# Division of weighted values moved ahead of the feed-forward's two subtract-and-scale passes, and their transposes moved from the first unit of a pass into the second

## The chip, the cores and the metric

The kernel runs on one core of one Trainium2 chip. The time is the device time of one execution in microseconds (us). A core has five engines that run their own instruction streams and meet only at semaphores: TensorE (PE, matmuls and transposes; its weight loads are listed apart as PEld), VectorE (DVE), ScalarE (ACT), GpSimd (POOL) and SyncE (SP, which issues the DMAs here).

## The reference

The input is 16 sequences of 128 tokens with 128 features. Three blocks follow one another, each with a residual and a layer norm: a linear attention, a cross attention, and a stack of six layers. Nearly all the time goes into the six layers, and the change lies in them. Each layer does this:

```python
for i in range(DEPTH):                      # DEPTH = 6
    x = attn_layer(shift_tokens(x), Wqkv[i], q_scale[i], k_scale[i], Wo[i]) + x
    x = ffn_layer(shift_tokens(x), ln_g[i], ln_b[i], W1[i], b1[i], W2[i], b2[i]) + x

def attn_layer(x, Wqkv, qs, ksc, Wo):       # 16 heads of 64
    q, k, v = split heads of x @ Wqkv
    q = l2norm(q) * qs;  k = l2norm(k) * ksc
    q, k = rotated by position
    sim = q k^T * 8, masked to a window of 32 tokens and the one before
    out = softmax(sim) @ v
    return out @ Wo

def ffn_layer(x, g, bln, W1, b1, W2, b2):   # inner width 341
    xn = (x - mu) / sqrt(var + 1e-05) * g + bln
    a, gate = split(xn @ W1 + b1)
    return a * gelu(gate) @ W2 + b2
```

`shift_tokens` takes the second half of the features from the token before.

## The kernel before

**Units and passes.** In the six layers the work is cut into units: one unit is one sequence and one half of the heads (8 of 16). A pass `p` is two sequences, so four units, `k` = 0 to 3. There are 48 passes (6 layers by 8 pairs of sequences), and two more that only drain the pipeline. A hardware loop runs over the passes; its body writes the four units out one after the other, for each engine by hand. There is no scheduler: each engine executes in exactly the order of its `body(p)`, and the semaphores say only how long an instruction waits.

**The pipeline of a unit.** Within the slot `k` the engines work on several units at once: unit `k` is projected and rotated, `k - 1` gets its transposes, similarities and maximum, `k - 2` its probabilities transposed and weighted values, `k - 3` its output transposed and projected with `Wo`. The tile `o3` holds the weighted values of a unit divided by the sum of its probabilities, and it is the DVE function `weigh` that makes it (a reciprocal at L1019, then a multiplication at L1022, 128x512 out of PSUM). PE turns it over in `transpose_o` (L1670), ACT copies it out in `take_oT` (L1278), and PE multiplies it with `Wo` in `project_wo` (L1679). `weigh` waits for `weighted_v3` on PE (L1662).

**The feed-forward of a pass.** It belongs to the pair of sequences two passes back and is threaded through the units. At the end of slot 3, DVE takes the statistics (L1043 to L1051) and POOL the inverse root (L660). In slot 0 DVE runs `ff_apply`: two instructions at L1058, one for each sequence, that subtract the mean and multiply by the inverse root, 128x128 each, into `lnx`. PE turns both over in `transpose_xf` (L1690), the last thing of slot 0 on PE. ACT copies them out twice in `take_xfT` (L1319 and L1320: full, and rounded to the high part), the last thing of slot 0 on ACT. In slot 1, behind everything else, PE runs the hidden layer, ACT loads the table of the Gelu (L1369) and runs it (L1325), and DVE multiplies the halves (L1066). In slot 2 PE projects down (L1710).

**What else is named below.** PE at the head of each slot: `transpose_o`, the first of three matmul groups for queries and keys, `project_qka` (L1591 to L1593), the mask `mask3` (L1626, which waits until DVE has subtracted the maximum of the unit before, L1011), and `transpose_qk` (L1616). Later in the slot: `transpose_p3` (L1649), `weighted_v3` and the similarities `sims3` (L1638). ACT: the squares of the projection (L1267), which both wait for `project_qka` and release the DVE rotation `rotate` (L988); the exponentials `exps3` (L1313); the copies of transposed queries and keys `take_T` (L1272) and of the transposed probabilities `take_pT3` (L1284). DVE: the rotation, the sums of squares (L996), the row maximum (L1005) and its subtraction (L1011).

On ACT slot 1 begins with `take_oT`, then the squares, then `exps3`. So on ACT the order across the border of slots 0 and 1 is L1319, L1320, L1278, L1267, L1313.

Of the kernel before, what the change touches and what calls it, by code (L numbers as in the profile page):

```python
# [133 lines left out]
def live(t, k, lag):  # L134
    return not isinstance(t, int) or 0 <= t * UPER + k - lag < PASSES * UPER


def live_ff(t, back):
    return not isinstance(t, int) or 0 <= t - back < PASSES
# [21 lines left out]
def build(nc, t, out):  # L161
    ctx = ExitStack()
    early = ExitStack()
    with ctx:
# [284 lines left out]
        def nu(at, back=0):  # L449
            return at.u + (UCREDIT + 1 - back)  # L450

        def nx(at, ahead):
            return at.beta + (ahead + 1)
# [321 lines left out]
        def _(dve):  # L775
# [208 lines left out]
            def rotate(at, ab, qk_bank, sq_done, add_done, rot_done):  # L984

                dve.wait_ge(sq_done, nu(at))
                dve.wait_ge(add_done, nu(at, 1))
                dve.tensor_tensor(rt[:, ab, :, :].rearrange("p c (a h d) -> p c a h d", h=HQ, d=DH),  # L988
                                  qk_bank.rearrange("p (a h d) -> p a h d", h=HQ, d=DH).unsqueeze(1)
                                  .to_broadcast([P, 2, 2, HQ, DH]),  # L990
                                  rot_tab[:, at_batch(at.layer, 1), :, :, :].rearrange("p o c a d -> p (o c) a d")
                                  .unsqueeze(3).to_broadcast([P, 2, 2, HQ, DH]), ALU.mult
                                  ).then_inc(rot_done, 1)

            def square_sums(at, ab):
                ins = dve.tensor_reduce(ssq[:, ab, :], sq[:, ab, :].rearrange("p (g d) -> p g d", d=DH),  # L996
                                        AX.X, ALU.add)
                if ab == 1:
                    ins.then_inc(u_ssq_raw, 1)
# [15 lines left out]
            def weigh(at):  # L1015

                dve.wait_ge(u_o_ps, nu(at))
                dve.wait_ge(u_o, nu(at, 1))
                dve.reciprocal(rd3[:, :, :].unsqueeze(3), O3[:, :, :, DH:DH + 1]).then_inc(u_rden, 1)  # L1019
                dve.wait_ge(u_rden, nu(at))  # L1020
                dve.wait_ge(u_oT_ps, nu(at, 1))
                dve.tensor_tensor(o3[:, :, :, :].rearrange("p r e d -> p e r d"), O3[:, :, :, 0:DH],  # L1022
                                  rd3[:, :, :].unsqueeze(3).to_broadcast([P, 2, PAIRS, DH]),
                                  ALU.mult).then_inc(u_o, 1)
# [44 lines left out]
            def body(p):  # L1069
                for k in range(UPER):  # L1070
                    if live(p, k, 0):
                        at = Unit(p, k)
                        rotate(at, 0, QKB[at.half], u_sqa, u_adda, u_rota)
                        dve.wait_ge(u_ssq, nu(at, 1))
                        square_sums(at, 0)
                        rotate(at, 1, QKB[1 - at.half], u_sqb, u_addb, u_rotb)
                        square_sums(at, 1)
                    if k == 0 and live_ff(p, 2):
                        ff_apply(Ff(p, 2))
                    if live(p, k, 2):  # L1080
                        weigh(Unit(p, k - 2))
                    if live(p, k, 1):
                        row_max3(Unit(p, k - 1))
                        less_max3(Unit(p, k - 1))
                    if k == 2 and live_ff(p, 2):
                        if live(p, k, 3):
                            dve.wait_ge(u_y_ps, nu(Unit(p, k - 3)))
                        residual_ff(Ff(p, 2))
                    if live(p, k, 3):
                        residual_wo(Unit(p, k - 3))  # L1090
                    if k == 3 and live_ff(p, 1):
                        ff_stats(Ff(p, 1))
                    if k == 1 and live_ff(p, 2):
                        for j in range(FB):
                            gated(Ff(p, 2), j)
# [290 lines left out]
        def _(pe):  # L1386
# [232 lines left out]
            def transpose_x3(slot, ps):  # L1619
                pe.transpose(ps, xin3[:, slot, :], ident[:, :]).then_inc(x3_ps, 1)  # L1620
# [46 lines left out]
            def transpose_o(at):  # L1667
                pe.wait_ge(u_o, nu(at))
                for r in range(PAIRS):
                    mm = pe.transpose(PT3[:, r * P:(r + 1) * P],  # L1670
                                      o3[:, r, :, :].rearrange("p e d -> p (e d)"), ident[:, :])
                mm.then_inc(u_oT_ps, 1)
# [11 lines left out]
            def transpose_xf(ff, at):  # L1684

                pe.wait_ge(ln_out, ff.n + LN_FF)
                if at is not None:
                    pe.wait_ge(u_v, nu(at))
                for j in range(PAIR):
                    mm = pe.transpose(QKB[0][:, j * P:(j + 1) * P], lnx[:, j, :], ident[:, :])  # L1690
                mm.then_inc(f_T, 1)
# [23 lines left out]
            def body(p):  # L1715
                for k in range(UPER):
                    at = Unit(p, k)
                    ffn = live_ff(p, 2)
                    ff = Ff(p, 2)
                    if at.half == 0 and live(p, k, 1):  # L1720
                        pe.wait_ge(x3_hi, nx(Unit(p, k - 1), 2))
                    if live(p, k, 3):
                        transpose_o(Unit(p, k - 3))
                    if live(p, k, 0):
                        if k == 0:
                            pe.wait_ge(wq_split, p + LPASS)
                        project_qka(at)
                    if live(p, k, 1):
                        mask3(Unit(p, k - 1))
                        if live(p, k, 4):  # L1730
                            pe.wait_ge(u_y, nu(Unit(p, k - 4)))
                        if ffn and k == 3:
                            pe.wait_ge(f_x, ff.n + FCREDIT)
                        transpose_qk(Unit(p, k - 1), 0, u_sca, u_ta_ps)
                    if live(p, k, 0):
                        if ffn and k == 1:
                            pe.wait_ge(f_xT, ff.n)
                        if ffn and k == 2:
                            pe.wait_ge(f_h, ff.n * FB + (1 - FB))
                        project_qkb(at)  # L1740
                    if live(p, k, 2):
                        transpose_p3(Unit(p, k - 2))
                    if live(p, k, 1):
                        pe.wait_ge(u_qkTa, nu(Unit(p, k - 1)))
                        transpose_qk(Unit(p, k - 1), 1, u_scb, u_tb_ps)
                    if live(p, k, 0):
                        project_v(at)
                    if live(p, k, 2):
                        if ffn and k == 2:
                            pe.wait_ge(f_h, ff.n * FB)  # L1750
                        weighted_v3(Unit(p, k - 2))
                    if live(p, k, 0) and at.half == 1:
                        pe.wait_ge(ld_xin[at.bpair], p * 32 + 64)
                        transpose_x3(at.bpair, PT3[:, 0:P])
                    if live(p, k, 1):
                        sims3(Unit(p, k - 1))
                    if ffn and k == 2:
                        if live(p, k, 4):
                            pe.wait_ge(u_y, nu(Unit(p, k - 4)))
                        if live(p, k, 1):  # L1760
                            pe.wait_ge(u_qkTb, nu(Unit(p, k - 1)))
                        down(ff)
                    if live(p, k, 3):
                        if k == 3:
                            pe.wait_ge(ld_wo, p * 16 + 16)
                        project_wo(Unit(p, k - 3))
                    if ffn and k == 0:
                        transpose_xf(ff, at if live(p, k, 0) else None)
                    if ffn and k == 1:
                        pe.wait_ge(w1_split, ff.layers)  # L1770
                        pe.wait_ge(f_split, ff.n)
                        if live(p, k, 0):
                            pe.wait_ge(u_v, nu(at))
                            pe.wait_ge(u_rotb, nu(at))
                        hidden(ff, 0)
                        if live(p, k, 2):
                            pe.wait_ge(u_o, nu(Unit(p, k - 2)))
                        hidden(ff, 1)
                        hidden(ff, 2)
# [80 lines left out]
```

## Time and profile before

| | us |
|---|---|
| median of 3 runs | 2116.55 |
| lowest and highest | 2116.48, 2120.02 |
| the profiled execution, its own time | 2114.24 |
| its span in the profile | 2112.2 |
| PE busy in the span | 1902.9 |
| DVE busy | 1535.5 |
| ACT busy | 1471.7 |
| POOL busy | 1165.1 |

All times in rows are counted from the start of the span. The stretch that the rows come from is the pass around 1001 to 1035 us, one of the third layer; the 48 passes lie between about 480 and 2080 us. A row of the timeline gives start and duration of one instruction, or of several alike merged. PE's ends are modelled, and instructions of one engine overlap in part: the start of the next one can lie ahead of the end of the one before.

### The profile page before, as it was taken

The page shows a single profiled execution, that of the slowest core. Times are in us where ns is not written, and L with a number is a line of the kernel's source. Part 1 is how long each engine was busy: PE and PEld are TensorE (multiplying, and loading weights), DVE is VectorE, ACT ScalarE, POOL GpSimd, SP SyncE. Part 2 cuts the span into 40 slices and gives each one's busy share as a digit, 9 for nine tenths or more (in the row PEclk, how much of TensorE's full clock was granted, in tenths as well). Part 3 has the DMA queues.
Part 4 walks back from the last instruction along what each step waited for, and adds up shares of the span by engine and source line. Part 5 has one row for each costly group of instructions (what it writes and reads, how often), then busy time and mean ns, then how long its engine had stood idle before and what let it go on. Part 6 is the DMA issues. An engine that isn't in the chain of part 4 may idle for free.

```text
span 2112.2 us, 94659 instructions
## 1 busy us (share of the span) xinstructions
PE 1902.9 (90%) x35512; PEld 1547.9 (73%) x35512; DVE 1535.5 (73%) x3057; ACT 1471.7 (70%) x3385; POOL 1165.1 (55%) x1208
## 2 busy tenths in 40 slices
PE   5699999278999999999999999999999999999993
PEld 3488888256777777777777777777777777777772
DVE  4544444766778778887878887887877888787874
ACT  1255555256787878878787887878778787878771
POOL 1011111365666666666666666666666666676661
PEclk8799999679999999999999999999999999999996
DMA  4000000022222232222222222222223222222220
GB/s 126 3 6 4 4 4 3 27 63 70 69 69 70 67 80 67 69 71 69 76 68 73 66 70 70 75 71 68 73 66 80 65 70 72 68 69 65 75 66 27
DMA packets 178533, 125.43 MB, mean 59 GB/s; under 512 B 67413, under 2 KB 177214, under 8 KB 178238
## 3 DMA queue, kind: packets, MB, share of 16 engines
q1 hardware_dynamic: 178494, 124.93, 23.1%
q8 instruction: 22, 0.36, 0.1%
q14 instruction: 17, 0.14, 0.0%
HBM read 24.66 MB, written 1.05 MB: 12 GB/s over the span
## 4 chain that ended last, share of the span: by engine, by line
PE 59%; issue 12%; DVE 12%; ACT 9%; POOL 1%; DVEq 1%; DMA 0%; ACTq 0%; POOLq 0%; SPq 0%
PE psum L1662 5%; PE psum L1638 5%; PE psum L1616 5%; PE psum L1679 5%; PE psum L1591 5%; PE psum L1593 4%; PE psum L1592 4%; PE psum L1649 4%; PE psum L1710 4%; PE psum L1670 3%; DVE rt L988 3%; DVE lnx L1058 3%; PE psum L1542 2%; PE psum L1549 2%; ACT sq L1267 2%
## 5 line engine op out<-in xcount | busy, mean ns | idle before, releaser
L708 POOL TENSOR_TENSOR ra<-rt 128x512 f32<-128x512 f32 x384 | 493.0, 1284 | 411.0 <-DVE rt L988 410.9
L988 DVE TENSOR_TENSOR rt<-psum,rot_tab 128x1024 f32<-128x1024 f32 x384 | 468.5, 1220 | 136.8 <-ACT sq L1267 136.8
L716 POOL TENSOR_TENSOR qks<-ra,rn 128x512 f32<-128x512 f32 x384 | 393.0, 1045 | 137.3 <-ACT rn L1308 137.3
L1591 PE MATMUL psum<-wh,xTh 128*128 (+1 forms) x576 | 278.8, 484 | 1.6 <-DVE rt L988 0.8
L996 DVE TENSOR_REDUCE ssq<-sq 128x8 f32<-128x512 f32 x384 | 259.6, 676 | 0.0
L1267 ACT ACTIVATE sq<-psum 128x512 f32<-128x512 f32 x384 | 230.4, 600 | 26.9 <-PE psum L1593 20.9
L1616 PE MATMUL psum<-ident,qks 128*128 128x128 f32 x1536 | 237.3, 277 | 0.9 <-POOL qks L716 0.9
L1272 ACT ACTIVATE qkT<-psum 128x512 f32<-128x512 f32 x384 | 230.9, 601 | 2.2 <-PE psum L1616 2.1
L1593 PE MATMUL psum<-wh,xTl 128*128 (+1 forms) x576 | 229.2, 398 | 0.0
L1679 PE MATMUL psum<-wo,oT 128*128 (+1 forms) x1536 | 219.8, 287 | 10.0 <-issue 3.5
L1592 PE MATMUL psum<-wl,xTh 128*128 (+1 forms) x576 | 227.4, 395 | 0.0
L1679 PEld LDWEIGHTS psum<-wo,oT 128*128 128x128 f32 x1536 | 188.3, 193 | 29.5 <-issue 24.7
L1662 PEld LDWEIGHTS psum<-vw,pT 64*32 64x32 f32 x12288 | 134.2, 105 | 71.1 <-issue 71.1
L1616 PEld LDWEIGHTS psum<-ident,qks 128*128 128x128 f32 x1536 | 172.9, 141 | 13.9 <-POOL qks L716 1.6
L1278 ACT ACTIVATE oT<-psum 128x512 f32<-128x512 f32 x192 | 115.1, 599 | 89.6 <-PE psum L1670 89.6
L1638 PE MATMUL psum<-qkT 64*32 64x64 f32 (+1 forms) x12288 | 162.5, 219 | 4.8 <-issue 4.8
L1662 PE MATMUL psum<-vw,pT 64*32 64x65 f32 x12288 | 165.4, 225 | 1.4 <-ACT pT L1284 1.3
L1649 PE MATMUL psum<-ident,pr 128*128 128x128 f32 x768 | 121.9, 281 | 42.1 <-ACT oT L1278 28.7
L1649 PEld LDWEIGHTS psum<-ident,pr 128*128 128x128 f32 x768 | 84.0, 140 | 98.2 <-issue 47.9
L1313 ACT ACTIVATE pr<-pr 128x512 f32<-128x512 f32 x192 | 120.2, 626 | 49.7 <-DVE pr L1011 49.7
L1638 PEld LDWEIGHTS psum<-qkT 64*32 64x32 f32 x12288 | 133.7, 105 | 17.2 <-issue 5.7
L670 POOL TENSOR_TENSOR pr<-pr,rden 128x312 f32<-128x312 f32 x64 | 45.3, 708 | 180.9 <-DVE rden L915 180.9
(158 smaller groups left out, 4077.0 us busy)
## 6 DMA issues: line engine op xcount, KB each, us to landing
vw<-v SPq DMA_DIRECT2D x1152, 65.0 KB, 2.0
vw<-v SPq DMA_DIRECT2D x384, 32.5 KB, 1.8
wst<-in_w_qkv_chunks SPq DMA_DIRECT2D x57, 192.0 KB, 2.4
xin<-x SPq DMA_DIRECT2D x100, 32.0 KB
xin<-x SPq DMA_DIRECT2D x100, 31.8 KB
wo<-in_w_o_chunks SPq DMA_DIRECT2D x48, 64.0 KB, 2.4
lnz<-x SPq DMA_DIRECT2D x96, 31.8 KB
wkv<-in_L_xattn_Wkv SPq DMA_DIRECT2D x1, 2048.0 KB, 10.6
```

What stands on the lines that cost most here:

```text
L708: pool.tensor_tensor(halves(ra[:, ab, :]), halves(rt[:, ab, 0, :]), halves(rt[:, ab, 1, :])[:, :, ::-1, :], ALU.add).then_inc(add_done, 1)
L716: pool.tensor_tensor(qks[:, ab, :].rearrange("p (g d) -> p g d", d=DH), ra[:, ab, :].rearrange("p (g d) -> p g d", d=DH), rn[:, ab, :].uns ...
L988: dve.tensor_tensor(rt[:, ab, :, :].rearrange("p c (a h d) -> p c a h d", h=HQ, d=DH), qk_bank.rearrange("p (a h d) -> p a h d", h=HQ, d=D ...
L1267: act.activation(sq[:, ab, :], qk_bank, ACT.Square).then_inc(sq_done, 1)
L1591: pe.matmul(ps, xh, whi, start=True, stop=False)
L1592: pe.matmul(ps, xh, wlo, start=False, stop=False)
L1593: return pe.matmul(ps, xl, whi, start=False, stop=True)
L1616: mm = pe.transpose(TB_[:, j * P:(j + 1) * P], qks[:, ab, j * P:(j + 1) * P], ident[:, :])
L1638: mm = pe.matmul(S3[w * WINDOW:(w + 1) * WINDOW, e, r, lo * WINDOW:2 * WINDOW], qkT[d, r // 2, r % 2, w * WINDOW:(w + 1) * WINDOW], qkT[d, ...
L1649: mm = pe.transpose(PT3[:, r * P:(r + 1) * P], pr[:, at.half, r, :], ident[:, :])
L1662: mm = pe.matmul(O3[w * WINDOW:(w + 1) * WINDOW, e, r, :], pT[j, 0, r, w * WINDOW:(w + 1) * WINDOW], vw[j, at.half, w, r, :], start=True, ...
L1679: mm = pe.matmul(TB_[:, 0:D], oT[:, 0, j, :], wo[:, at_batch(at.slot, 1), j, :].rearrange("p o n -> p (o n)"), start=(r == 0), stop=(r == ...
```

## The change

Two calls are written in another place. On DVE, in slot 0, `weigh` for the unit two back now comes ahead of `ff_apply`. On PE, `transpose_xf` no longer stands at the end of slot 0 but in slot 1, directly behind that slot's `transpose_o` and ahead of its `project_qka`. ACT, POOL and SP keep their order, and no instruction or wait is added or taken away.

```diff
@@ DVE, body(p) @@
                         square_sums(at, 1)
+                    if live(p, k, 2):
+                        weigh(Unit(p, k - 2))
                     if k == 0 and live_ff(p, 2):
                         ff_apply(Ff(p, 2))
-                    if live(p, k, 2):
-                        weigh(Unit(p, k - 2))
                     if live(p, k, 1):
                         row_max3(Unit(p, k - 1))
@@ PE, body(p) @@
                     if live(p, k, 3):
                         transpose_o(Unit(p, k - 3))
+                    if ffn and k == 1:
+                        transpose_xf(ff, Unit(p, 0) if live(p, 0, 0) else None)
                     if live(p, k, 0):
                         if k == 0:
...
                         project_wo(Unit(p, k - 3))
-                    if ffn and k == 0:
-                        transpose_xf(ff, at if live(p, k, 0) else None)
                     if ffn and k == 1:
                         pe.wait_ge(w1_split, ff.layers)
```

DVE in slot 0 of a pass, from the second rotation to the subtraction of the maximum (`rd` and `o` are the reciprocal and the divided values, `lnx` the normalised input of the feed-forward):

```order
 L988 TENSOR_TENSOR rt<-psum,rot_tab 128x1024
 L996 TENSOR_REDUCE ssq<-sq 128x8
+L1017 REGISTER_ALU
+L1018 REGISTER_ALU
+L1019 RECIPROCAL rd<-psum 128x8
+L1022 TENSOR_TENSOR o<-psum,rd 128x2x4x64
 L1056 REGISTER_ALU
 L1058 TENSOR_SCALAR lnx<-lnz,lnmv,lnrs 128x128 x2
-L1017 REGISTER_ALU
-L1018 REGISTER_ALU
-L1019 RECIPROCAL rd<-psum 128x8
-L1022 TENSOR_TENSOR o<-psum,rd 128x2x4x64
 L1005 TENSOR_REDUCE mx<-psum 128x8
```

The two of `weigh` now stand ahead of the two of `ff_apply`; the row maximum follows both, as before.

PE at the border of slots 0 and 1, from the last matmuls of `project_wo` to the first of `project_qka`:

```order
 L1679 ISA
 L1679 MATMUL psum<-wo,oT 128x128
+L1670 MATMUL psum<-ident,o 128x128 x4
 L1686 REGISTER_ALU
 L1690 MATMUL psum<-ident,lnx 128x128 x2
-L1670 MATMUL psum<-ident,o 128x128 x4
 L1591 ISA
 L1591 MATMUL psum<-wh,xTh 128x512
```

The two pairs of transposes change places: `o` goes first and `lnx` second, both still ahead of the projection.

ACT at the same border, the same before and after the change:

```order
L1319 ACTIVATE xfT<-psum,vec 128x256 [waits f_T]
L1320 ACTIVATE xfTh<-psum,vec 128x256
L1277 REGISTER_ALU [waits u_oT_ps]
L1278 ACTIVATE oT<-psum 128x512 [waits u_y_ps]
L1265 REGISTER_ALU
L1267 ACTIVATE sq<-psum 128x512 [waits u_ssq_raw,u_qka_ps]
L1313 ACTIVATE pr<-pr 128x512 [waits u_sub]
```

Here nothing moved: the copies of `lnx` (which wait for `f_T`, the semaphore of L1690) still stand ahead of the copy of the transposed `o`.

## Rows read from the trace of the kernel before

**Rows 1.** The page: busy time, share of the span and instructions of each engine.
```profile
PE 1902.9 (90%) x35512; PEld 1547.9 (73%) x35512; DVE 1535.5 (73%) x3057; ACT 1471.7 (70%) x3385; POOL 1165.1 (55%) x1208
```

**Rows 2.** Chain that ended last, in one pass: start us, us, what.
```profile
1015.18 0.70 DVE o L1022
...
1015.92 0.66 PE psum L1670 x4
...
1021.42 0.89 PE psum L1638 x37
...
1022.33 0.70 DVE mx L1005
...
1024.43 1.05 ACT L1369
...
1026.82 0.45 ACT sq L1267
...
1027.77 0.61 ACT oT L1278
...
1028.52 0.63 PE psum L1649 x4
```

**Rows 3.** Timeline of DVE: start us, us, instruction, [idle before <-releaser].
```profile
1013.84 1.18 DVE L1058 TENSOR_SCALAR lnx<-lnz,lnmv,lnrs 128x128 f32<-128x128 f32 x2
1014.95 0.20 DVE L1019 RECIPROCAL rd<-psum 128x8 f32<-128x8 f32 x1
1015.18 0.69 DVE L1022 TENSOR_TENSOR o<-psum,rd 128x512 f32<-128x512 f32 x1
1015.78 0.68 DVE L1005 TENSOR_REDUCE mx<-psum 128x8 f32<-128x512 f32 x1
1016.50 0.69 DVE L1011 TENSOR_TENSOR pr<-psum,mx 128x512 f32<-128x512 f32 x1
...
1017.95 1.23 DVE L988 TENSOR_TENSOR rt<-psum,rot_tab 128x1024 f32<-128x1024 f32 x1 [0.56 <-ACT sq L1267]
```

**Rows 4.** Timeline of PE in slots 0 and 1 of that pass.
```profile
1012.64 0.86 PE L1662 MATMUL psum<-vw,pT 64*32 64x65 f32 x64
...
1015.26 0.38 PE L1690 MATMUL psum<-ident,lnx 128*128 128x128 f32 x2
...
1017.25 0.39 PE L1626 MATMUL psum<-mask_bf,ident_bf 128*128 128x256 bf16 x2
...
1017.85 0.47 PE L1591 MATMUL psum<-wh,xTh 128*128 x1
...
1018.63 0.60 PE L1649 MATMUL psum<-ident,pr 128*128 128x128 f32 x4
1019.07 0.60 PE L1616 MATMUL psum<-ident,qks 128*128 128x128 f32 x4
```

**Rows 5.** Timeline of ACT at the border of slots 0 and 1.
```profile
1015.69 0.56 ACT L1319 ACTIVATE xfT<-psum,vec 128x256 f32<-128x256 f32 x1 [0.74 <-PE psum L1690]
1016.15 0.56 ACT L1320 ACTIVATE xfTh<-psum,vec 128x256 fp32r<-128x256 f32 x1
1016.70 0.60 ACT L1278 ACTIVATE oT<-psum 128x512 f32<-128x512 f32 x1
1017.32 0.60 ACT L1267 ACTIVATE sq<-psum 128x512 f32<-128x512 f32 x1
1017.81 0.62 ACT L1313 ACTIVATE pr<-pr 128x512 f32<-128x512 f32 x1
1018.33 0.59 ACT L1272 ACTIVATE qkT<-psum 128x512 f32<-128x512 f32 x1
```

**Rows 6.** Timeline of ACT in the pass that drains the pipeline.
```profile
2061.11 0.56 ACT L1320 ACTIVATE xfTh<-psum,vec 128x256 fp32r<-128x256 f32 x1
2061.56 0.59 ACT L1278 ACTIVATE oT<-psum 128x512 f32<-128x512 f32 x1
```

**Rows 7.** Waits: engine line waited for: us in total, times, longest us.
```profile
PE psum L1670 <- DVE o L1022: 12.6, 46, 0.5
```

## The prediction, made before the changed kernel was run

> **What bounds the kernel now.** I read the busy shares first: PE is the busiest engine at 90%, and DVE and ACT follow at 73% and 70% [rows 1]. No engine is full, so the order of work between them decides, and the view for that is the chain of work that ended last, in one pass [rows 2]. The reader is to see in it that the bound changes hands four times. At the end of slot 0 it is DVE: the division L1022 at 1015.18. Then PE, from the transposes of `o` at 1015.92 without a break through slot 1 to the similarities L1638, which end at 1022.31. Then DVE with the row maximum (1022.33) and, behind it, ACT with the exponentials, the Gelu's table load (1024.43), the squares of slot 2 (1026.82) and `take_oT` (1027.77). Then PE again, from 1028.52 on. A delay that reaches the row maximum of slot 1 therefore reaches PE in slot 2, and the next pass.
>
> The place of the change is the border of slots 0 and 1, so I laid the timelines of the three engines side by side [rows 3 to 5]. Three things end there within a tenth of a microsecond. PE waits for `o` (it does so 46 times, 12.6 us in all [rows 7], about 0.27 a time). ACT goes from L1320 into `take_oT` at 1016.70 and into the squares at 1017.32 with no gap. The mask L1626 starts at 1017.25, just behind the end of L1011 on DVE (1016.50 + 0.69 = 1017.19). A step that helps one of the three gains nothing unless it helps all.
>
> **DVE: the swap.** Nothing is added, so the pair's total stays. `weigh` can start where `ff_apply` starts now, 1013.84, since the weighted values on PE ended at 1012.64 + 0.86 = 1013.50 [rows 4]. Its reciprocal takes 0.23 to the next start (1014.95 to 1015.18), the division 0.60 (1015.18 to 1015.78) [rows 3]. So `o` starts at 14.07 and is done at 14.76 instead of 15.87 (I leave out the 10 in front from here), 1.11 earlier. `ff_apply` starts at 13.84 + 0.83 = 14.67 and is done 1.18 later, at 15.85 instead of 15.02: 0.83 later. The row maximum stays at 15.78, L1011 too, and so does the mask on PE at 17.25, which waits for L1011.
>
> The 0.60 deserves a look, because it is shorter than the instruction it follows: L1022 lasts 0.69 and the next starts 0.09 ahead of its end [rows 3]. The Trainium skill, page "VectorE: DVE Perf Modes", section "The DRAIN you can't avoid", says that the next instruction does not start until the pipe is empty; taken as the end in the profile, that would put `ff_apply` 0.09 later and the sum below 45 x 0.09 = 4 us higher. The rows contradict that reading, and I keep 0.60.
>
> **PE: the swap.** The transposes of `lnx` start at 1015.26 now, directly behind `project_wo` [rows 4], 0.24 after `lnx` was done. After the change the transposes of `o` take that place: `o` is done at 14.76, so its wait (46 times) is gone, and they run from 15.26 to about 15.7. Then PE waits for `lnx`. From the end of `o` to PE's start behind it there are 0.05 (15.87 to 15.92), so the transposes of `lnx` start at 15.85 + 0.05 = 15.90 and, at 0.38 for the two, or 0.44 from a standing start (four take 0.66 there and 0.60 elsewhere [rows 2, 4]), end at 16.28 to 16.34 instead of 15.64. The projection behind them starts at about 16.13 (four transposes took 0.42 to the next start, two take half) instead of 16.34: 0.2 earlier. That gain is lost at once at the mask, still held until 17.25.
>
> **ACT: the order that stays.** Here the cost arises. ACT's first copy of `lnx` starts 0.05 behind the transposes (15.64 to 15.69), so at 16.33 to 16.39, not 15.69: 0.64 to 0.70 later. The second follows 0.46 later. Then `take_oT`. Its start 0.55 behind L1320 is set by PE's transposes now (they end at 1016.58 [rows 2]); where these were done early the distance is 0.45 [rows 6]. After the change they are done early. The squares follow `take_oT` by a pitch of 0.48 to 0.52 (as L1313 and L1272 follow theirs [rows 5]); now they follow by 0.62, because they wait for the projection. So the squares start at 16.36 + 0.46 + 0.45 + 0.49 = 17.76, between 17.72 and 17.95 with every pitch at its other end (0.55 for the copy among them), instead of 17.32: **0.44 later, 0.40 to 0.63**. The slack on the way took 0.2 of the 0.66. `take_oT` itself could have run at about 15.75, but its data arrive while ACT's next instruction is a copy of `lnx`.
>
> **From the squares to the pass.** The rotation of slot 1 starts 0.03 behind the end of the squares (17.92 to 17.95 [rows 3, 5]), with DVE idle ahead of it, so DVE shifts by 0.44 and stays shifted. The exponentials follow the squares on ACT: they end at 18.43 + 0.44 = 18.87, and the transposes on PE, now at 18.63 [rows 4], start at 18.91: 0.28 later. The next ones on PE, at 19.07 now, wait for ACT's copy L1272, done at 18.92 + 0.44 = 19.36, so start at 19.40: 0.33 later. PE keeps 0.33 to the similarities, which end 0.33 later. The row maximum needs both: by DVE's own queue it had some 0.08 of slack, for its start is 0.69 behind that of the division where the free pitch is 0.60, so DVE gives 0.44 - 0.09 = 0.35 and PE 0.33. I take **0.36 per pass**, and from the ends of the shift 0.33 to 0.54. From there the chain of rows 2 has no slack (maximum, exponentials, table load, Gelu, squares, `take_oT`, PE): 0.36 arrives at 1028.52, and the pass is 0.36 longer. At that end PE is the bound again to the end of slot 0, and the same picture repeats.
>
> **Covers named.** `project_qkb` at 1017.85 writes the bank that L1320 reads; L1320 now ends at 16.71 and will end at 16.82 + 0.56 = 17.38, so 0.47 of slack is left (with it gone PE would be later by what is missing). POOL's split of the high part is as much later, and its result is needed only by the hidden layer behind 1022. The SP queue waits for nothing that moved: its loads follow `u_v`, `u_y` and `x3_ps`.
>
> **Sum.** 48 passes have a feed-forward. The first starts behind the weights' first split, and the last two have no rotation in slot 1 to hold up. 45 are left: 45 x 0.36 = 16.2 us. By the profiled execution's own time that is 2114.24 + 16.2 = 2130.4; the median lies 2.3 above that execution, a tenth of a per cent, so 2116.55 + 16.2 = **2132.8**. The ends 0.33 and 0.54 give 2131.4 and 2140.9; with a fifth of a microsecond of hidden slack that I did not find, 0.16 a pass, 2123.8.
>
> **Rivals.**
> (a) The whole delay of the transposes reaches the pass: 0.66, because no slack of ACT or at the row maximum is real (PE's ends are modelled). 45 x 0.66 = 29.7, 2146. For it: DVE is nearly without idle time in slot 1. Against: both pitches are seen, 0.62 against some 0.49 at the squares. 6%.
> (b) It is faster. One mechanism: the mask is not bound by L1011 but by PE's own chain, as the chain view draws it (L1670 straight into the projection). Then the 0.2 by which the projection starts earlier counts, and it does from the point where the squares are no later than now, that is, if ACT can take `oT` ahead of the copies of `lnx` or these start 0.4 earlier than I think. 45 x 0.2 = 9 us, 2107.5. Against: ACT's order is fixed and unchanged, and the mask starts 0.06 behind L1011's end. 4%.
> (c) Nothing to measure: the later squares are taken up in slot 1, where the exponentials, the sums or the hidden layer have more slack than rows 4 show, 2116 to 2119. The hidden layer does end before the Gelu's table is loaded, so PE's part of the delay would be absorbed; but DVE's and ACT's are themselves the chain. 6%.
> That the order does not change cannot be: the order printed above is the one executed. 84% is left for the forecast.
>
> **How the numbers follow.** 0.2% of this kernel is 4.2 us, about what a measurement can tell from no change. The forecast and (a) are slower by more: 0.84 and 0.06. (c) is within, (b) faster. The range must hold 8 in 10: it reaches from 0.16 a pass (2124) to just short of (a) at 2144, which leaves out (a), (b), (c) and some tail of the forecast, under 2 in 10.
>
> **What would show it.** In the profile after: `o` done about 1.1 ahead of now relative to the second rotation, `ff_apply` behind it; PE idle ahead of L1690 for about 0.2, with DVE's `lnx` as releaser, and no longer ahead of L1670; ACT's idle time ahead of L1319 up from 0.74 to about 1.4; ACT running L1319, L1320, L1278, L1267 with no gap; DVE's idle time ahead of the rotation of slot 1 up from 0.56 to about 1.0; the mask where it was; PE idle ahead of L1649 in slot 1, where there was none. In the chain, L1058, L1690 and L1319 appear in each pass in place of L1022 and L1670. Wrong it would be if the squares of slot 1 are not later relative to slot 0's second rotation, or are later and the row maximum of slot 1 is not.

## The result: 0.55% slower

| | before | changed |
|---|---|---|
| median, 8 runs each | 2115.53 us | 2127.32 us |
| lowest and highest | 2111.49, 2120.02 | 2122.00, 2131.65 |
| the profiled execution, its span | 2112.2 | 2120.0 |

The ratio of the changed kernel to the one before is 1.0055, 95% interval 1.004 to 1.007: 11.8 us by the medians, where 16.2 were forecast, and inside the range. The profiled execution of the changed kernel was the fastest of its eight (2122.0), so its span is nearer to that of before than the medians are. The loss took the path that was forecast, but two terms of the working were wrong; the time alone does not show that, the profile does.

The page's shares, to be held against [rows 1]:

```profile
PE 1903.6 (90%) x35512; PEld 1545.7 (73%) x35512; DVE 1508.6 (71%) x3057; ACT 1459.4 (69%) x3385; POOL 1171.1 (55%) x1208
```

The instructions are the same and PE's busy time is too, but DVE's fell by 26.9 us. A swap of two calls should not do that. What became shorter shows in the timelines of the four engines at the border of slots 0 and 1, as in [rows 3 to 5] for before. First DVE:

```profile
1010.65 1.21 DVE L988 TENSOR_TENSOR rt<-psum,rot_tab 128x1024 f32<-128x1024 f32 x1
...
1012.60 0.69 DVE L1022 TENSOR_TENSOR o<-psum,rd 128x512 f32<-128x512 f32 x1
1013.21 0.59 DVE L1058 TENSOR_SCALAR lnx<-lnz,lnmv,lnrs 128x128 f32<-128x128 f32 x2
1013.72 0.68 DVE L1005 TENSOR_REDUCE mx<-psum 128x8 f32<-128x512 f32 x1
...
1016.68 1.23 DVE L988 TENSOR_TENSOR rt<-psum,rot_tab 128x1024 f32<-128x1024 f32 x1 [1.36 <-ACT sq L1267]
```

The pair L1058 takes 0.59 here; it took 1.18 in [rows 3]. Over the six layers the busy time of L1058 fell from 55.5 to 31.1 us, which is 24.4 of DVE's 26.9. Next the POOL timelines, of before and of the changed kernel:

```profile
1013.41 1.28 POOL L708 TENSOR_TENSOR ra<-rt 128x512 f32<-128x512 f32 x1 [0.35 <-DVE rt L988]
1015.02 2.05 POOL L716 TENSOR_TENSOR qks<-ra,rn 128x512 f32<-128x512 f32 x2 [0.33 <-ACT rn L1308]
```

```profile
1011.94 1.27 POOL L708 TENSOR_TENSOR ra<-rt 128x512 f32<-128x512 f32 x1 [0.36 <-DVE rt L988]
1013.55 2.15 POOL L716 TENSOR_TENSOR qks<-ra,rn 128x512 f32<-128x512 f32 x2 [0.34 <-ACT rn L1308]
```

Before, POOL's addition ran until 1014.69, over the start of L1058 at 1013.84, and L1058 ended 0.33 later. Now it ends at 1013.21, where L1058 starts. POOL's L716, which now meets the end of L1058, took 2.15 for its two instead of 2.05. That is the first sign that one waits for the other; experiments 3 and 5 test it.

PE and ACT of the changed kernel:

```profile
1013.79 0.60 PE L1670 MATMUL psum<-ident,o 128*128 128x128 f32 x4
1014.23 0.38 PE L1690 MATMUL psum<-ident,lnx 128*128 128x128 f32 x2
1014.37 0.47 PE L1591 MATMUL psum<-wh,xTh 128*128 x1
...
1015.19 0.39 PE L1626 MATMUL psum<-mask_bf,ident_bf 128*128 128x256 bf16 x2
...
1017.22 0.66 PE L1649 MATMUL psum<-ident,pr 128*128 128x128 f32 x4 [0.44 <-ACT pr L1313]
```

```profile
1014.65 0.57 ACT L1319 ACTIVATE xfT<-psum,vec 128x256 f32<-128x256 f32 x1 [1.18 <-PE psum L1690]
1015.12 0.56 ACT L1320 ACTIVATE xfTh<-psum,vec 128x256 fp32r<-128x256 f32 x1
1015.56 0.59 ACT L1278 ACTIVATE oT<-psum 128x512 f32<-128x512 f32 x1
1016.04 0.60 ACT L1267 ACTIVATE sq<-psum 128x512 f32<-128x512 f32 x1
```

PE no longer waits for `o`, and it does not wait for `lnx` either: that was done at 1013.80, and L1690 starts at 1014.23 because the four transposes of `o` now stand ahead of it. ACT stands idle for 1.18 instead of 0.74 until they are through. The mask comes earlier than before, and PE gives that back in one piece, 0.44, ahead of L1649, where it waits for ACT's exponentials.

To compare kernels whose passes start at other times, I count from the start of DVE's second rotation L988 in slot 0 (1012.12 before, 1010.65 here). Each figure is the median over the passes that have both a feed-forward and a rotation (44 to 46 in each trace). Nearly all passes lie within some 0.05 of it; only the length of a pass differs more, at the border of two layers, where it is some 2 us longer in both kernels.

| | L1058 done | L1690 starts | mask | squares of slot 1 | L1649 | row maximum | a pass |
|---|---|---|---|---|---|---|---|
| before | 2.90 | 3.15 | 5.13 | 5.19 | 6.51 | 10.21 | 33.50 |
| changed | 3.15 | 3.59 | 4.54 | 5.39 | 6.57 | 10.38 | 33.66 |

0.16 a pass over 45 passes is 7.2 us. The two spans differ by 7.8, but not for this reason alone; the parts are set against each other behind the experiments.

### The profile page after: what moved, and what is told of

It is laid out like the page before. It is cut to its first block, busy times and chain, and to the rows that moved or that the text cites. A ratio compares the mean times of both kernels' runs of the same rounds, so it can differ in the third digit from the quotient of the medians.

```text
span 2120.0 us, 94659 instructions
## 1 busy us (share of the span) xinstructions
PE 1903.6 (90%) x35512; PEld 1545.7 (73%) x35512; DVE 1508.6 (71%) x3057; ACT 1459.4 (69%) x3385; POOL 1171.1 (55%) x1208
## 4 chain that ended last, share of the span: by engine, by line
PE 67%; ACT 11%; issue 11%; DVE 5%; POOL 1%; ACTq 0%; DMA 0%; DVEq 0%; POOLq 0%; SPq 0%
PE psum L1679 7%; PE psum L1662 7%; PE psum L1638 7%; PE psum L1616 6%; PE psum L1649 5%; PE psum L1591 5%; PE psum L1593 4%; PE psum L1592 4%; PE psum L1710 4%; PE psum L1670 3%; ACT oT L1278 3%; PE psum L1542 2%; PE psum L1549 2%; ACT L1369 2%; ACT hT L1325 2%
## 5 line engine op out<-in xcount | busy, mean ns | idle before, releaser
L708 POOL TENSOR_TENSOR ra<-rt 128x512 f32<-128x512 f32 x384 | 492.7, 1283 | 411.3 <-DVE rt L988 411.2
L988 DVE TENSOR_TENSOR rt<-psum,rot_tab 128x1024 f32<-128x1024 f32 x384 | 468.2, 1219 | 173.7 <-ACT sq L1267 173.7
L716 POOL TENSOR_TENSOR qks<-ra,rn 128x512 f32<-128x512 f32 x384 | 397.4, 1055 | 136.0 <-ACT rn L1308 136.0
L996 DVE TENSOR_REDUCE ssq<-sq 128x8 f32<-128x512 f32 x384 | 259.3, 675 | 0.0
L1662 PEld LDWEIGHTS psum<-vw,pT 64*32 64x32 f32 x12288 | 135.2, 106 | 71.7 <-issue 71.6
L1649 PE MATMUL psum<-ident,pr 128*128 128x128 f32 x768 | 124.9, 285 | 61.4 <-ACT pr L1313 33.3
L1649 PEld LDWEIGHTS psum<-ident,pr 128*128 128x128 f32 x768 | 80.8, 141 | 131.0 <-ACT pr L1313 83.7
L1662 PE MATMUL psum<-vw,pT 64*32 64x65 f32 x12288 | 166.6, 226 | 1.3 <-ACT pT L1284 1.3
```

Source lines behind the costliest of these rows:

```text
L708: pool.tensor_tensor(halves(ra[:, ab, :]), halves(rt[:, ab, 0, :]), halves(rt[:, ab, 1, :])[:, :, ::-1, :], ALU.add).then_inc(add_done, 1)
L716: pool.tensor_tensor(qks[:, ab, :].rearrange("p (g d) -> p g d", d=DH), ra[:, ab, :].rearrange("p (g d) -> p g d", d=DH), rn[:, ab, :].uns ...
L1649: mm = pe.transpose(PT3[:, r * P:(r + 1) * P], pr[:, at.half, r, :], ident[:, :])
L1662: mm = pe.matmul(O3[w * WINDOW:(w + 1) * WINDOW, e, r, :], pT[j, 0, r, w * WINDOW:(w + 1) * WINDOW], vw[j, at.half, w, r, :], start=True, ...
```

## Experiments

The theory after the result (A): on DVE the swap was a gain, because it took L1058 out from under POOL's addition; the whole loss is on PE, where four transposes now stand ahead of those that ACT waits for; and what reaches the pass is the shift of ACT's squares in slot 1. All ratios are to the kernel before, with 95% intervals. Results first, then one by one; the figures in the middle columns are counted as above.

| | pair L1058 | L1690 starts | squares | a pass | ratio |
|---|---|---|---|---|---|
| before | 1.18 | 3.15 | 5.19 | 33.50 | 1 |
| changed | 0.59 | 3.59 | 5.39 | 33.66 | 1.0055 |
| e1 DVE half only | 0.59 | 3.21 | 5.08 | 33.40 | 0.9983 |
| e2 PE half only | 1.18 | 4.29 | 6.10 | 34.40 | 1.0188 |
| e3 before, addition gated | 0.59 | 3.15 | 4.96 | 33.35 | 0.9971 |
| e4 changed, `o` first on ACT | 0.59 | 3.59 | 5.26 | 33.53 | 1.0008 |
| e5 changed, conflict put back | 1.80 | 4.41 | 6.28 | 34.59 | 1.0237 |
| e6 e3 and the PE half | 0.60 | 3.71 | 5.52 | 33.82 | 1.0074 |
| e7 e3, one copy on DVE | 0.59 | | 4.71 | 33.43 | 0.9975 |
| e8 e7, the copy one place later | 0.59 | | 4.70 | 33.08 | 0.9908 |

### 1. Only the DVE half

```diff
@@ DVE, body(p), against before @@
+                    if live(p, k, 2):
+                        weigh(Unit(p, k - 2))
                     if k == 0 and live_ff(p, 2):
                         ff_apply(Ff(p, 2))
-                    if live(p, k, 2):
-                        weigh(Unit(p, k - 2))
```

> Only the DVE half of the change: weigh ahead of ff_apply; on PE the transposes of lnx stay at the end of slot 0, ahead of those of o. Theory A: in the changed kernel the pair of L1058 took 0.59 us instead of 1.18, because it now begins where POOL's addition L708 has ended, so the DVE half is a gain and the PE half is the whole loss. By it lnx is done about 3.15 after the start of slot 0's second rotation, PE's transposes of lnx start at 3.20 (3.15 before), the squares of slot 1 at about 5.0 (5.19 before, 5.40 in the changed kernel), the mask at 4.5 (5.13 before), and each of 45 passes is 0.20 to 0.25 us shorter than before: 2105 to 2107 us, ratio to before 0.995. Theory B: the shorter L1058 is not worth anything, since the squares follow ACT's queue and everything else in slot 1 has slack; then the time is that of before, ratio 1.000. A pass 0.33 or more longer, as the prediction had it for both halves together, would need lnx to be done at 3.73.

Measured: 0.9983 (0.9971 to 0.9994). By its interval the DVE half alone is a gain, of 0.10 us a pass and thus half of what theory A expected. The start of L1690 came as worked out (3.21), but on PE:

```profile
1182.35 0.44 PE L1690 MATMUL psum<-ident,lnx 128*128 128x128 f32 x2
1182.63 0.60 PE L1670 MATMUL psum<-ident,o 128*128 128x128 f32 x4
```

the two transposes took 0.44, not 0.38, with the short wait ahead of them, and the squares stand at 5.08, not 5.0. Theory B (worth nothing) does not hold: the squares moved by -0.11 and the pass by -0.10.

### 2. Only the PE half

```diff
@@ DVE, body(p), against the changed kernel @@
+                    if k == 0 and live_ff(p, 2):
+                        ff_apply(Ff(p, 2))
                     if live(p, k, 2):
                         weigh(Unit(p, k - 2))
-                    if k == 0 and live_ff(p, 2):
-                        ff_apply(Ff(p, 2))
```

> Only the PE half of the change: the transposes of lnx in slot 1 behind those of o; DVE runs ff_apply ahead of weigh as before. Theory A: PE waits for o (done 3.75 after the start of the second rotation), then turns lnx over at 4.22, ACT copies from 4.64, squares of slot 1 at 6.03 (5.19 before): 0.84 later, of which about 0.78 arrives at the pass. 45 x 0.78 = 35 us: 2150, ratio 1.017. Theory C: what costs in the changed kernel is not the four transposes ahead of lnx but the later ff_apply; then this kernel, which keeps ff_apply early, is within 0.3% of before. L1058 keeps its 1.18 per pair by both.

Measured: 1.0188 (1.0167 to 1.0209), near A and far from C. In the PE timeline of this kernel

```profile
1168.45 0.66 PE L1670 MATMUL psum<-ident,o 128*128 128x128 f32 x4 [0.49 <-DVE o L1022]
1168.95 0.38 PE L1690 MATMUL psum<-ident,lnx 128*128 128x128 f32 x2
```

`lnx` lay ready since 2.90, yet its transposes start at 4.29: behind the wait for `o` and behind its four transposes. The two halves are -0.10 and +0.90 a pass alone and +0.16 together, so they do not add up: with `weigh` first, the PE half costs only its queue place, without it a wait as well.

### 3. POOL's addition held back until L1058 is through

```diff
@@ POOL, body(p), against before @@
                         add(at, 0, u_rota, u_sca, u_adda)
+                        if k == 0 and live_ff(p, 2):
+                            pool.wait_ge(ln_out, Ff(p, 2).n + LN_FF)
                         add(at, 1, u_rotb, u_scb, u_addb)
```

> The kernel before with one wait added on POOL: in slot 0 its second addition (L708 there) starts only when ff_apply is done. Theory A: L1058 is long (1.18 a pair) because it cannot run beside POOL's addition; with the addition held back the pair takes 0.59 to 0.60, lnx is done at 2.32 and o at 3.17 after the start of the second rotation (2.90 and 3.75 before), the squares of slot 1 start at 4.97 (5.19 before), the mask at about 4.5, and a pass is 0.2 to 0.25 shorter: 2105 to 2107, ratio 0.995. The later POOL work has slack: the scaled queries and keys are needed at 5.36 and are ready at about 4.8. Theory D: the first L1058 is long for a reason on DVE itself (it follows a reduction, or its pointer operands were written late); then the pair stays at 1.18 and the time is that of before or some microseconds more.

Measured: 0.9971 (0.9957 to 0.9986). DVE's order is that of before, and behind the same reduction the pair is 0.59. Its timeline (lines below the added wait are two higher here):

```profile
1013.83 0.68 DVE L998 TENSOR_REDUCE ssq<-sq 128x8 f32<-128x512 f32 x1
...
1014.43 0.59 DVE L1060 TENSOR_SCALAR lnx<-lnz,lnmv,lnrs 128x128 f32<-128x128 f32 x2
...
1015.10 1.27 POOL L708 TENSOR_TENSOR ra<-rt 128x512 f32<-128x512 f32 x1 [1.46 <-DVE lnx L1060]
```

So theory D (a reason on DVE alone) is out: what makes L1058 long is POOL's addition beside it. POOL's work slipped by more than a microsecond in each pass and nobody waited for it. The squares stand at 4.96, where 4.97 was expected; the pass gained 0.15, not 0.20 to 0.25. Why it gained less was not tried. It was not that PE's own stream had no gap left, since experiment 8 gets another 0.27 out of the pass.

### 4. ACT takes `o` first

```diff
@@ ACT, body(p), against the changed kernel @@
                         if live(p, k, 3):
                             take_oT(Unit(p, k - 3))
+                        if k == 1 and live_ff(p, 2):
+                            take_xfT(Ff(p, 2))
...
-                    if k == 0 and live_ff(p, 2):
-                        take_xfT(Ff(p, 2))
```

> The changed kernel with ACT's order turned too: take_oT ahead of the two copies of lnx (take_xfT moves into slot 1, behind take_oT). Theory A: the loss passes through ACT, which stands idle before L1319 while the transposed o is ready. With o first: copy of o at 3.8 after the second rotation's start, lnx at 4.27 and 4.74, squares at 5.2 (5.19 before, 5.40 in the changed kernel). The pass is then at or a little under that of before: 33.4 to 33.5 instead of 33.66 us, 2110 to 2116, ratio to before 0.998 to 1.000. Theory E: the loss does not pass through ACT but through PE, whose order is that of the changed kernel; then the ratio stays at 1.005.

Measured: 1.0008 (0.9994 to 1.0021). ACT's timeline:

```profile
1014.30 0.60 ACT L1278 ACTIVATE oT<-psum 128x512 f32<-128x512 f32 x1 [1.04 <-PE psum L1670]
1014.79 0.56 ACT L1319 ACTIVATE xfT<-psum,vec 128x256 f32<-128x256 f32 x1
1015.24 0.57 ACT L1320 ACTIVATE xfTh<-psum,vec 128x256 fp32r<-128x256 f32 x1
1015.69 0.60 ACT L1267 ACTIVATE sq<-psum 128x512 f32<-128x512 f32 x1
```

With PE's and DVE's order as in the changed kernel, most of the loss is gone: a pass is 0.03 longer than before, not 0.16. It did pass through ACT, as an idle stretch ahead of a copy whose data were late while other data lay ready; theory E (through PE, ratio 1.005) is out.

### 5. The conflict put back into the changed kernel

```diff
@@ POOL, body(p), against the changed kernel @@
+                        if k == 0 and live_ff(p, 2):
+                            pool.wait_ge(u_rden, nu(Unit(p, k - 2)))
                         add(at, 1, u_rotb, u_scb, u_addb)
```

> The changed kernel with one wait added on POOL: in slot 0 its second addition (L708) starts only when the reciprocal of weigh is done, about 1.98 after the start of DVE's second rotation, so it runs to about 3.27 and lies over ff_apply again, as it did in the kernel before. Theory A (L1058 cannot run beside POOL's addition): ff_apply, free to start at 2.55, takes 1.05 to 1.1 instead of 0.59 and ends at 3.61 to 3.65 (3.15 in the changed kernel); PE's transposes of lnx start at about 3.70 (3.59), the squares at 5.5 (5.39), the pass is 0.10 to 0.12 longer than in the changed kernel, 33.77 us, so some 5 us more than it: ratio to before 1.007 to 1.008. Theory D (the length has a reason on DVE alone, behind a reduction): the pair stays at 0.59 behind the division, and the time is that of the changed kernel, 1.0055.

Measured: 1.0237 (1.0223 to 1.0251), the right direction and some eight times the size: a pass is 0.93 longer than in the changed kernel, where 0.10 to 0.12 was expected. Theory A expected one stall; the timeline of DVE and POOL shows two:

```profile
1026.77 1.80 DVE L1060 TENSOR_SCALAR lnx<-lnz,lnmv,lnrs 128x128 f32<-128x128 f32 x2
1028.49 0.68 DVE L1007 TENSOR_REDUCE mx<-psum 128x8 f32<-128x512 f32 x1
```

```profile
1026.20 1.28 POOL L708 TENSOR_TENSOR ra<-rt 128x512 f32<-128x512 f32 x1 [1.06 <-DVE rd L1021]
1027.44 2.05 POOL L716 TENSOR_TENSOR qks<-ra,rn 128x512 f32<-128x512 f32 x2
```

The delayed addition runs to 1027.48 and the first scaling follows it without a gap, to about 1028.5. The pair of L1060 ends at 1028.57. It follows the division here, not a reduction as in the kernel before, and is long all the same, so theory D is out from this side too. Before the change there was a gap of 0.33 on POOL between the two, in which DVE got through. So the price of such a meeting is not one POOL instruction but POOL's stretch without a gap, and here it came to 1.21 us on DVE in each pass (1.80 less 0.59), of which 0.93 reached the pass.

### 6. The PE half with both inputs early

The edit is that of e3 and the PE half of the change, with DVE's order as before.

> The kernel before with POOL's addition gated as in e3 and with the PE half of the change: lnx done at 2.31 and o at 3.17, so neither pair of transposes waits for DVE, and only their order differs from e3. Theory A: the loss of the PE half is the time of the four transposes of o that now stand ahead of those of lnx, 0.42 to 0.44, which ACT's copies inherit: lnx at 3.62 on PE, squares at 5.42 (4.96 in e3), exponentials as much later; the pass is 0.3 to 0.35 longer than e3's 33.35, near 33.67, and the ratio to before is 1.005, like the changed kernel's though ff_apply is done 0.8 earlier. Theory C: the loss in the changed kernel comes from the later ff_apply; then this kernel is as fast as e3, 0.997.

Measured: 1.0074 (1.0061 to 1.0088), where e3 has 0.9971. PE's timeline:

```profile
1161.37 0.66 PE L1672 MATMUL psum<-ident,o 128*128 128x128 f32 x4
1161.86 0.38 PE L1692 MATMUL psum<-ident,lnx 128*128 128x128 f32 x2
```

`lnx` was done at 2.32, as early as in e3 and 0.83 earlier than in the changed kernel, and the loss is still there, 0.47 a pass against e3 (0.3 to 0.35 expected; `o` is done only 0.05 before PE takes it, and the transposes start from a standing start). Theory C, that the later `ff_apply` is what costs, is out for the second time.

### 7 and 8. A faster version

In e3 the squares wait on ACT behind the two copies of `lnx` and that of `o`. One of the copies can be made by DVE, which stands idle there.

```diff
@@ ACT, take_xfT, against e3 @@
-                act.activation(xfT[:, :, :], ps, ACT.Identity, bias=vec[:, 1:2], scale=vec[:, 0:1])
@@ DVE @@
+            def copy_xfT(ff):
+                dve.wait_ge(f_xT, ff.n)
+                dve.tensor_scalar(xfT[:, :, :], QKB[0][:, 0:PAIR * P].rearrange("p (j t) -> p j t", t=P),
+                                  vec[:, 0:1], vec[:, 1:2], ALU.mult, ALU.add).then_inc(f_xTd, 1)
...
+                    if k == 0 and live_ff(p, 2):
+                        copy_xfT(Ff(p, 2))
```

POOL's split and PE's `project_qkb` wait for the new semaphore `f_xTd` in place of `f_xT`. In e7 the call stands behind `less_max3`, in e8 one place later, behind `residual_wo`.

> The kernel of e3 (addition gated, order of PE as before the change) with one of ACT's two copies of lnx, the full one (L1319), made by DVE out of PSUM behind the subtraction of the maximum in slot 0, where DVE stands idle for 0.92 us ahead of slot 1's rotation. If what sets a pass is the start of ACT's squares in slot 1, as e1 to e6 bear out (shifts of the squares of -0.23, -0.11, +0.07, +0.33, +0.91 and +1.09 us gave passes -0.15, -0.10, +0.03, +0.32, +0.90 and +1.09), one copy less ahead of them lets them start at 4.7 (4.96 in e3, 5.19 before), where the projection on PE is the next bound. The pass is then 0.1 to 0.2 shorter than e3's 33.35, near 33.2: 2100 to 2106 us, ratio to before 0.992 to 0.996. If instead PE's own stream is already the bound in e3 (its rows show no wait over 0.2 in slot 1), the pass stays at 33.3 to 33.35 and the ratio at 0.997.

Measured: 0.9975 (0.9964 to 0.9986), no better than e3. The squares did start at 4.71, so the rule that they set the pass has an end. DVE's timeline and PE's row in the chain show the new wait:

```profile
1018.41 0.54 DVE L1068 TENSOR_SCALAR xfT<-psum,vec 128x256 f32<-128x256 f32 x1
1018.86 0.28 DVE L1033 TENSOR_TENSOR x<-x,psum 128x128 f32 x1
```

```profile
1018.86 0.28 DVE x L1033
1019.15 0.04 issue
1019.19 0.66 PE psum L1626 x4
```

The copy pushed the residual addition back, and PE's transposes of queries and keys (L1626 here) wait for it, because they write the same bank.

> As e7, with the DVE copy one place later, behind the residual addition of slot 0 (L1030 of the kernel before). In e7 the squares did start at 4.71 after the second rotation, as worked out, but the copy stood ahead of the residual addition, for which PE's transposes of slot 1 (L1616) wait to have their bank free: they started at 5.18 where e3 has 4.82. If that wait was what e7 gave back, the transposes start at 4.8 again, the exponentials at 5.2 and the pass is 33.15 to 33.25 us (e3 33.35, e7 33.43): 2100 to 2106 us, ratio 0.992 to 0.995. If PE's own stream is the bound by now, the pass is that of e3, ratio 0.997.

Measured: 0.9908 (0.989 to 0.9926), median 2095.25 us. One place later in DVE's queue is worth 0.35 us a pass. PE's transposes of queries and keys start at 4.82 again, as in e3, where e7 had 5.18, while the squares stand where they stood in e7. Three passes in a row:

```profile
1072.91 0.59 DVE L1061 TENSOR_SCALAR lnx<-lnz,lnmv,lnrs 128x128 f32<-128x128 f32 x2
1105.96 0.59 DVE L1061 TENSOR_SCALAR lnx<-lnz,lnmv,lnrs 128x128 f32<-128x128 f32 x2
1139.02 0.59 DVE L1061 TENSOR_SCALAR lnx<-lnz,lnmv,lnrs 128x128 f32<-128x128 f32 x2
```

The median pass lasts 33.08 us, 0.07 less than the shortest expected. This version beats both kernels, by 0.92% the one before.

## Why the prediction came out as it did

**The path was right.** The loss goes from the later transposes of `lnx` through ACT's idle time (0.74 to 1.18, 1.4 forecast) into the squares of slot 1, the exponentials, PE and the row maximum. The chain that ended last in the changed kernel does go from PE to ACT at this place:

```profile
1013.96 0.44 PE psum L1670 x4
1014.39 0.23 PE psum L1690 x2
...
1014.65 0.04 ACT xfT L1319
```

L1690 and L1319 are in it, as forecast. L1058, which should have been, is not, and L1670, which should have left it, is still there: PE did not wait for `lnx`. e4 shows the ACT part of it by removing it. The division became 1.11 earlier, as worked out, and bought nothing here. The pitches on ACT were right: 0.47, 0.44 and 0.48 between the starts of its four instructions, together 1.39 against 1.40.

**The step that failed is the duration of `ff_apply`.** "The pair's total stays" and "is done 1.18 later, at 15.85" took a duration of the trace with the instruction to another place. It held a stall of 0.59. The trace of before had said so, in the view of the tile `lnx` (shortest, median and longest, in ns):

```profile
L1058 DVE TENSOR_SCALAR lnx<-lnz,lnmv,lnrs x96: 332/345/930, 504.2 to 2078.7; 128x128 f32<-128x128 f32 x96
```

The same form takes 332 or 930 ns, and the 1.18 that I moved is a pair of one of each. With the right 0.59, `lnx` is done at 3.15 counted from the second rotation, not at 3.73, and PE reaches L1690 at 3.59 by its own queue, not at 3.78 by waiting. That is 0.19 less for the squares: 0.20 measured, 0.44 forecast (of the rest, some 0.03 is that the two transposes took 0.38, without a standing start, where I had taken the middle of 0.38 and 0.44). The wait of 0.2 ahead of L1690 that I named as a sign of the forecast did not appear.

**What follows from it missed too.** The row maximum of slot 0 did not stay but came 0.59 earlier, and so did the mask (5.13 to 4.54), and PE had the time to spend; it lost it ahead of L1649, waiting for ACT. DVE's idle time ahead of the rotation of slot 1 rose to 1.36, not 1.0, for the same reason. Rival (b) had the mask bound by PE's own chain and not by L1011. It moved with L1011: that ended at 4.48 (3.79 + 0.69), the mask started at 4.54, the same 0.06 behind it as before. The earlier mask and projection brought no gain, because PE then waited for the exponentials on ACT.

**From the squares to the pass.** I took 0.36 of 0.44, on the ground that both DVE and PE had slack at the row maximum. This was the second term that was mis-sized, 0.08 forecast against 0.04 measured, and it is worth less than 2 us. The runs show little slack above the old place of the squares: shifts of 0.07, 0.20, 0.33, 0.91 and 1.09 gave passes 0.03, 0.16, 0.32, 0.90 and 1.09 longer. Below it, -0.11 and -0.23 gave -0.10 and -0.15, and -0.49 in e8 gave -0.42 (in e7 the same shift gave only -0.07, for the wait that e8 took away). Rival (a) was right that this slack is small, but not that ACT has none: its first copy came 0.44 later (3.57 to 4.01) and the squares 0.20, so ACT took up 0.24 as the pitches said. The forecast's two errors went in opposite directions: the overlong `ff_apply` added, the slack at the maximum took off. The first was by far the larger, so the forecast for a pass, 0.36, was more than twice the 0.16 measured. That 0.16 is also the lower edge of my range is luck: I had come to it by a hidden slack of 0.2, and what was hidden was the stall.

One sum of the prediction does not come out: the upper end for the squares, 16.39 + 0.46 + 0.55 + 0.52, is 17.92 and not 17.95, a shift of 0.60 and not 0.63. The 2140.9 for the upper end would be 2139.5 with it; the forecast and the range do not hang on it. The 0.60 from the division to the next start did hold: L1058 starts 0.61 behind L1022 in the changed kernel. The section of the Trainium skill that the prediction held this against, "The DRAIN you can't avoid" on the page "VectorE: DVE Perf Modes", goes on that an instruction which is not held starts earlier, so rows and page do not contradict each other.

**The count of passes, and what it leaves over.** 45 x 0.16 = 7.2 us is what the mechanism accounts for, where 16.2 were forecast and the medians show 11.8. The 7.8 between the spans is no proof of the 7.2. From the first to the last of the 46 second rotations that have an `ff_apply` behind them, the trace of before takes 1522.8 us and that of the changed kernel 1532.5, so 9.7 more; its passes also began 3.1 earlier in the span (499.3 against 502.4), ahead of the first `ff_apply`. Much of what the 9.7 have over the 7.2 lies in two passes at the start of a layer, near 1049 and 1594 us. They lasted 35.22 and 35.68, where the same passes of before lasted 33.51 and 33.58. The first of them, on PE, DVE and POOL:

```profile
1047.21 1.18 PE L1662 MATMUL psum<-vw,pT 64*32 64x65 f32 x63
```

```profile
1048.53 0.21 DVE L1019 RECIPROCAL rd<-psum 128x8 f32<-128x8 f32 x1 [0.39 <-PE psum L1662]
1048.77 0.69 DVE L1022 TENSOR_TENSOR o<-psum,rd 128x512 f32<-128x512 f32 x1
1049.38 1.98 DVE L1058 TENSOR_SCALAR lnx<-lnz,lnmv,lnrs 128x128 f32<-128x128 f32 x2
```

```profile
1049.23 2.04 POOL L716 TENSOR_TENSOR qks<-ra,rn 128x512 f32<-128x512 f32 x2 [0.34 <-ACT rn L1308]
```

The granted clock of TensorE was 0.57 from 1046.0 to 1048.5 us here, so part of that stretch ran at the lower of its two levels (1.2 and 2.4 GHz); in the same place of the trace of before it was 1.00. PE had stood idle for 1.92 ahead of L1649 before this, but for 1.94 in the kernel before as well. So L1662 came late, `weigh` waited for it, and `ff_apply`, which now stands behind `weigh`, slid over two POOL instructions that follow each other. That is a cost of the new order on DVE that the prediction left out: `ff_apply` inherits every wait of `weigh`. In the kernel before it stands ahead of `weigh` and has no such wait. Whether the change also makes the lower clock more likely is not shown, since there is one trace of each kernel. What is left up to the 11.8 of the medians stays open; the executions of the changed kernel differ by up to 9.65 us among themselves, and the one profiled was the fastest.

## What to carry to other kernels

A duration in a profile belongs to its place. Before an instruction is moved with its duration, compare that with its shortest copies in the same trace and look at what the other engines run over it. And when an order is turned on one engine, ask of each consumer what stands ready in its queue behind the thing that is now late: here the copy of `o` lay ready behind the copy of `lnx`, and turning the consumer's order (e4) or the producer's back (e1) undid it, all but 0.03 us a pass (e4) or all of it (e1).

## What the runs showed of the hardware

DVE's subtract-and-scale from SBUF to SBUF (L1058, two of 128x128 in float32) did not run beside POOL's tensor operations: 0.59 for the two when POOL was idle or ended where they began (and when POOL's L716 began during the second, it was that one that took longer, 2.15 instead of 2.05), 1.18 with one POOL instruction over their start, 1.80 with two that follow each other closely. The profile counts the stall as busy time of the DVE instruction, with no idle time and no releaser. The DVE instructions that read PSUM show no such lengthening: L1022 took 0.69 before and after, beside POOL's L716 in one case and its L708 in the other. Nor does the reduction L996, though it reads and writes SBUF: it took 673 to 680 ns in all its 384 executions of before, almost all of them beside a POOL instruction, and 673 to 678 in e3, where 46 of them had none beside them.

The Trainium skill, page "SBUF — State Buffer", section "SBUF: two separate sides", describes a port pair that GpSimd and VectorE share: an exclusive lock held for the whole instruction, taken by a VectorE instruction in a two-port mode or with two inputs in SBUF (this one only against a GpSimd instruction that reads SBUF), while the loser blocks fully. The traces agree with the exclusion, in e3 and e5 in both directions of the test. That it is this lock and no other was not tried.
